# Constants, weights and the ones spread over an opening that starts one tile at a time; tiles six and seven normalised and transposed one body earlier

### What does this kernel compute?

```python
def attn(x):                     # 16 heads of 16
    q, k, v = x @ Wq.T, x @ Wk.T, x @ Wv.T
    scores = einsum(q, k) / 4    # causal mask, softmax
    return (softmax(scores) @ v) @ Wo.T + bo
def ffn(x):                      # hidden width 1024
    hidden = silu(x @ W1.T) * (x @ W3.T)
    return fwht(hidden) @ W2.T   # Walsh-Hadamard transform
x = x + layernorm(attn(layernorm(x)))
x = x + layernorm(ffn(layernorm(x)))
```

### Which lines change?

In the opening, tile 0 alone is transposed and projected first; the transposes of tile a + 1 stand between the two q/k products and the v product of tile a. Each projection weight has a semaphore of its own, and TensorE's first q/k product waits for the two q/k weights only, its first v product for the third. VectorE writes the ones of the first K buffer (only the 64 rows that need them), GpSimd those of the second after the power operations of all five early tiles. The copies and subtractions of Wo and its bias move from the end of the opening into body -1, step 4, and the bf16 constants are made by VectorE after tile 2's second q/k product. The load of W2 is issued ahead of tile 3's stores instead of behind them. In the bodies, tile 6 is normalised and transposed late in body 0 (it was early in body 1), tile 7 late in body 1 (it was early in body 2); their q, k and v products follow at the first steps of bodies 1 and 2. From tile 8 on all stays as it was.

```diff
+AHEAD = {(10, 1): ("lnT", 1)}
+TRANSPOSED = {(0, 1): ("qk", 0), (2, 0): ("qk", 1), (3, 1): ("v", 0), (1, 2): ("maxT", 1), (5, 2): ("maxT", 0)}
+EARLY_0 = Plan({**EARLY.uses, **AHEAD}, {}, FULL.places, {}, {})
+EARLY_1 = Plan({**TRANSPOSED, **AHEAD}, {}, FULL.places, {}, {})
+EARLY_2 = Plan(TRANSPOSED, {}, FULL.places, {}, {})
...
-FRONT = [("lnT", 0, 0), ("lnT", 0, 1)] + [use for a in range(4) for use in
-                                          ([("qk", 0, a), ("qk", 1, a), ("v", 0, a)] + [("lnT", 0, a + 2)] * (a < 2))]
-
-
-def plan_of(second, maxima, front, wo_stage):
-    if not (second or maxima):
-        return TAIL
-    return EARLY if not wo_stage else FULL if front else LATE
-
-
-def uses_of(second, maxima, front, wo_stage, ffn_stage):
-
-    has = {("maxT", 1): second, ("maxT", 0): maxima, "lnT": front, "qk": front, "v": front, "attn": wo_stage, "ln2T": wo_stage,
-           "ffn": ffn_stage, "down": ffn_stage}
-    uses = plan_of(second, maxima, front, wo_stage or ffn_stage).uses
-    return {u: at for at, u in uses.items() if has.get(u, has.get(u[0]))}
+FRONT = [("lnT", 0, 0)] + [use for a in range(4) for use in
+                           [("qk", 0, a), ("qk", 1, a)] + [("lnT", 0, a + 1)] * (a < 3) + [("v", 0, a)]]
...
+def plan_of(t):
+    if 0 <= t < 3:
+        return (EARLY_0, EARLY_1, EARLY_2)[t]
+    return EARLY if t < 4 else FULL if t <= 10 else LATE if t < NT else TAIL
+
+
+def uses_of(t):
+
+    has = {("maxT", 1): 0 <= t < NT, ("maxT", 0): t < NT - 1, "attn": 4 <= t <= 19, "ln2T": 4 <= t <= 19, "ffn": t >= 5, "down": t >= 5}
+    return {u: at for at, u in plan_of(t).uses.items() if has.get(u, has.get(u[0], True))}
...
-    return {"lnT": t + 5, "qk": t + 5, "v": t + 5, "maxT": t + 1 - j, "attn": t - 4, "ln2T": t - 4, "ffn": t - 5, "down": t - 5}[kind]
+    return {"lnT": t + 5 + j, "qk": t + 5, "v": t + 5, "maxT": t + 1 - j, "attn": t - 4, "ln2T": t - 4, "ffn": t - 5, "down": t - 5}[kind]
...
-                    sp.wait_ge(ones_set, t + 1)
+                    sp.wait_ge(ones_set[t], 2 - t)
...
-            for dst, src in ((raw_q, wqT), (raw_k, wkT)):
-                sp.dma_start(dst, src.rearrange("(k p) n -> p k n", p=P)).then_inc(proj_in, 16)
+            for n, (dst, src) in enumerate(((raw_q, wqT), (raw_k, wkT))):
+                sp.dma_start(dst, src.rearrange("(k p) n -> p k n", p=P)).then_inc(proj_in[n], 16)
             load_early(1)
-            sp.dma_start(raw_v, wvT.rearrange("(k p) n -> p k n", p=P)).then_inc(proj_in, 16)
+            sp.dma_start(raw_v, wvT.rearrange("(k p) n -> p k n", p=P)).then_inc(proj_in[2], 16)
...
             store_front(2, 0)
+            sp.dma_start(raw_w2, w2T.rearrange("(c p) n -> p c n", p=P)).then_inc(w2_in, 16)
             store_front(3, 0)
-            sp.dma_start(raw_w2, w2T.rearrange("(c p) n -> p c n", p=P)).then_inc(w2_in, 16)
...
-                if (kind, j, a) == ("qk", 0, 0):
-                    pe.wait_ge(hi_set, 3)
-                    pe.wait_ge(lo_set, 3)
+                if (kind, j, a) in (("qk", 0, 0), ("v", 0, 0)):
+                    n = 2 if kind == "qk" else 3
+                    pe.wait_ge(hi_set, n)
+                    pe.wait_ge(lo_set, n)
...
+            def late_weights():
+                act.wait_ge(rest_in, 64)
+                act.wait_ge(small_set, 1)
+                copy(bo_r[0][0:1, :], bo_row).then_inc(hi_set, 1)
+                copy(wo[0][:], raw_wo).then_inc(hi_set, 1)
...
                     if (t, s) == (-1, 4):
+                        late_weights()
                         hadamard_out()
...
-            act.wait_ge(proj_in, 48)
-            copy(wqk[0][:, :, 0:D], raw_q).then_inc(hi_set, 1)
-            copy(wqk[0][:, :, D:2 * D], raw_k).then_inc(hi_set, 1)
-            copy(wv[0][:], raw_v).then_inc(hi_set, 1)
+            for n, (dst, src) in enumerate(((wqk[0][:, :, 0:D], raw_q), (wqk[0][:, :, D:2 * D], raw_k), (wv[0][:], raw_v))):
+                act.wait_ge(proj_in[n], 16)
+                copy(dst, src).then_inc(hi_set, 1)
             for use in FRONT:
                 x_reader(*use, reused=False)
-            act.wait_ge(rest_in, 64)
-            act.wait_ge(small_set, 1)
-            copy(bo_r[0][0:1, :], bo_row).then_inc(hi_set, 1)
-            copy(wo[0][:], raw_wo).then_inc(hi_set, 1)
...
+                    if (t, s) == (-1, 4):
+                        split(3)
+                        split(4)
...
+                        if t in (0, 1) and (s, place) == (7, 0):
+                            front_stats(t + 6)
+                        if front and t not in (-1, 1, 2) and (s, place) == (1, 0):
                             front_stats(t + 5)
...
+                        if t in (0, 1) and (s, place) == (8, 1):
+                            front_ln(t + 6)
+                        if front and t not in (-1, 1, 2) and (s, place) == (1, 1):
                             front_ln(t + 5)
...
+            for rows in (slice(32, 64), slice(96, 128)):
+                nc.vector.memset(Ks[0][rows, :, :].bitcast(F32), 1.0).then_inc(ones_set[0], 1)
+            dve.wait_ge(x_in[0], 16)
+            front_stats(0, early=True)
+            front_ln(0, early=True)
             split(0)
-            early_ln(1)
             split(1)
-            split(2)
             for kind, j, a in FRONT:
+                if (kind, j) == ("qk", 0):
+                    dve.wait_ge(x_in[a + 1], 16)
+                    front_stats(a + 1, early=True)
                 x_reader(kind, j, a)
-                if (kind, j, a) == ("lnT", 0, 1):
-                    early_ln(2)
-                if kind == "qk" and j == 1 and a < 2:
-                    early_ln(a + 3)
-            split(3)
-            split(4)
-            nc.vector.tensor_copy(identB[:], identF[:]).then_inc(bf_set, 1)
-            nc.vector.tensor_scalar(maskB[:], upF, NEG, None, ALU.mult).then_inc(bf_set, 1)
+                if (kind, j) == ("qk", 0):
+                    front_ln(a + 1, early=True)
+                if (kind, j, a) == ("qk", 0, 0):
+                    split(2)
+                if (kind, j, a) == ("qk", 1, 2):
+                    dve.wait_ge(rest_in, 64)
+                    nc.vector.tensor_copy(identB[:], identF[:]).then_inc(bf_set, 1)
+                    nc.vector.tensor_scalar(maskB[:], upF, NEG, None, ALU.mult).then_inc(bf_set, 1)
...
+                    if t in (0, 1) and s == 8:
+                        rstd(0, a_ve, a_rs, t + 6)
+                    if front and t not in (-1, 1, 2) and s == 1:
                         rstd(0, a_ve, a_rs, t + 5)
...
-            rstd(0, a_ve, a_rs, 0)
+            for a in range(5):
+                rstd(0, a_ve, a_rs, a)
+            nc.gpsimd.memset(Ks[1][:].bitcast(F32), 1.0).then_inc(ones_set[1], 1)
             for i in range(2):
-                nc.gpsimd.memset(Ks[i][:].bitcast(F32), 1.0).then_inc(ones_set, 1)
-                if i == 0:
-                    rstd(0, a_ve, a_rs, 1)
-            rstd(0, a_ve, a_rs, 2)
-            for i in range(2):
-                nc.gpsimd.memset(Vg[i][:, :, :, DH:32], 1.0).then_inc(ones_set, 1)
-            for a in range(3, 5):
-                rstd(0, a_ve, a_rs, a)
+                nc.gpsimd.memset(Vg[i][:, :, :, DH:32], 1.0)
```

More of the change, by code:

```diff
@@ L197, in body @@
     def body(t, par, second, maxima, front, wo_stage, ffn_stage):
-        uses = uses_of(second, maxima, front, wo_stage, ffn_stage)
+        uses = uses_of(t)
         for s in range(NS):
@@ L342, in block @@
         rest_in = sem("rest_in")
-        proj_in = sem("proj_in")
+        proj_in = [sem(f"proj_in{n}") for n in range(3)]
         w2_in = sem("w2_in")
         w13_in = sem("w13_in")
-        small_set, ones_set = sem("small_set"), sem("ones_set")
+        small_set, ones_set = sem("small_set"), [sem(f"ones_set{n}") for n in range(2)]
         spare_set = sem("spare_set")
@@ L745, in body @@
             def body(t, par, second, maxima, front, wo_stage, ffn_stage):
-                uses, plan = uses_of(second, maxima, front, wo_stage, ffn_stage), plan_of(second, maxima, front, wo_stage)
+                uses, plan = uses_of(t), plan_of(t)
                 def use_half(s, place, i):
@@ L1050, in join_maxima, with split @@
                 minus_hi(mcat[:, c, :, 1, :], m0[:, :, q], mcat[:, c, :, 0, :]).then_inc(m_cat, 1)
+            def split(n):
+                dst, src, hi = ((wqk[1][:, :, 0:D], raw_q, wqk[0][:, :, 0:D]), (wqk[1][:, :, D:2 * D], raw_k, wqk[0][:, :, D:2 * D]),
+                                (wv[1][:], raw_v, wv[0][:]), (bo_r[1][0:1, :], bo_row, bo_r[0][0:1, :]),
+                                (wo[1][:], raw_wo, wo[0][:]))[n]
+                dve.wait_ge(hi_set, n + 1)
+                minus_hi(dst, src, hi).then_inc(lo_set, 1)
             def body(t, par, second, maxima, front, wo_stage, ffn_stage):
-                uses, plan = uses_of(second, maxima, front, wo_stage, ffn_stage), plan_of(second, maxima, front, wo_stage)
+                uses, plan = uses_of(t), plan_of(t)
```

(17 more changed lines are left out.)

### Where does the old version spend its time?

How to read it: one execution, slowest core, us unless ns; L and a number is a source line. 1 busy time by engine, 2 the same in 40 slices (tenths; PEclk the granted TensorE clock), 3 DMA queues, 4 the chain that set the end, 5 groups by cost and what they waited for, 6 DMA issues and landing times.

```text
span 942.7 us, 18837 instructions
## 1 busy us (share of the span) xinstructions
PE 875.6 (93%) x6928; PEld 590.2 (63%) x6928; DVE 642.0 (68%) x1304; ACT 525.0 (56%) x909; POOL 320.1 (34%) x534
## 2 busy tenths in 40 slices
PE   3899799998999999999999999999999999998996
PEld 3755254453556676766666676666565656688996
DVE  5667868668787676767776776767768685356653
ACT  2332655655756555655756555655657575744443
POOL 2006523123233333424232332433242333345444
PEclk9877989999999999999999999999999999999999
DMA  3637352343423332232323322222121222121100
GB/s 111 207 104 257 125 197 82 106 133 116 129 84 118 93 108 63 75 120 86 126 74 109 103 84 71 86 64 75 54 85 54 69 70 69 36 64 52 47 13 23
DMA packets 79309, 88.20 MB, mean 94 GB/s; under 512 B 12786, under 2 KB 61555, under 8 KB 79219
## 3 DMA queue, kind: packets, MB, share of 16 engines
q1 hardware_dynamic: 79218, 87.00, 29.2%
HBM read 48.43 MB, written 38.01 MB: 92 GB/s over the span
## 4 chain that ended last, share of the span: by engine, by line
PE 69%; DVE 12%; ACT 9%; issue 5%; POOL 3%; DMA 1%; SPq 1%; POOLq 0%; DVEq 0%; ACTq 0%
PE Rp L597 23%; PE Vp L730 13%; PE Rp L712 10%; PE Rp L674 8%; PE Rp L689 8%; ACT Pt L872 5%; DVE m L1037 5%; PE Rp L699 4%; ACT work L857 1%; DVE st L953 1%; POOL hh_lo L1173 1%; POOL rs L1145 1%; DVE work L965 1%; DVE work L1025 1%; DVE hw L1022 1%
## 5 line engine op out<-in xcount | busy, mean ns | idle before, releaser
L1037 DVE TENSOR_REDUCE m<-Rp 128x2 f32<-128x1024 f32 (+3 forms) x344 | 338.9, 1000 | 95.4 <-PE Rp L689 60.3
L872 ACT ACTIVATE Pt<-Rp 128x1024 f32<-128x1024 f32 (+2 forms) x352 | 292.3, 838 | 101.5 <-PE Rp L712 97.6
L730 PE MATMUL Vp<-Pt,Vg 128*32 128x512 f32 (+3 forms) x1536 | 171.2, 510 | 3.5 <-POOL Pt L1161 2.8
L712 PE MATMUL Rp<-Qs,Ks 50*128 50x512 f32 (+3 forms) x768 | 167.7, 441 | 6.2 <-DVE m L1037 3.4
L689 PE MATMUL Rp<-Ks,Qs 48*128 48x512 f32 (+3 forms) x768 | 148.4, 384 | 25.7 <-DVE m L1037 8.7
L712 PEld LDWEIGHTS Rp<-Qs,Ks 50*128 50x128 f32 x768 | 71.5, 186 | 149.2 <-issue 84.2
L1173 POOL TENSOR_TENSOR hh_lo<-work,hh_hi 128x256 fp32r<-128x256 f32 x128 | 93.6, 741 | 87.5 <-ACT hh_hi L801 87.3
L1022 DVE SCALAR_TENSOR_TENSOR hw<-work,Rp 128x256 f32<-128x256 f32 x128 | 53.8, 420 | 91.2 <-ACT work L842 80.2
L1158 POOL TENSOR_TENSOR spare_p<-spare_p 1x1 f32<-1x1 f32 x128 | 24.1, 188 | 265.4 <-ACT Pt L872 240.3
L597 PE MATMUL Rp<-nT_hi,w_hi 128*128 128x256 f32 x512 | 109.0, 294 | 0.0
L689 PEld LDWEIGHTS Rp<-Ks,Qs 48*128 48x128 f32 x768 | 75.7, 192 | 51.7 <-ACT Pt L872 21.9
(11 more groups left out here) (116 smaller groups left out, 1303.6 us busy)
## 6 DMA issues: line engine op xcount, KB each, us to landing
Qs<-qk_scratch SPq DMA_DIRECT2D x136, 96.0 KB, 2.3
Ks<-qk_scratch SPq DMA_DIRECT2D x136, 96.0 KB, 2.2
o_scratch<-On SPq DMA_DIRECT2D x32, 256.0 KB, 2.9
qk_scratch<-qk_hi SPq DMA_DIRECT2D x28, 256.0 KB, 3.2
qk_scratch<-qk_hi SPq DMA_DIRECT2D x12, 512.0 KB, 2.8
qk_scratch<-qk_lo SPq DMA_DIRECT2D x24, 256.0 KB, 3.2
work<-in_x SPq DMA_DIRECT2D x21, 256.0 KB, 2.9
work<-o_scratch SPq DMA_DIRECT2D x32, 128.0 KB
```

The lines of the kernel that those rows point to most:

```text
L712: mm = nc.tensor.matmul(pair("score", 2 * s + p, t)[:, half, at:at + n], Ks[par][lo:lo + 50, pp, kb * P:(kb + 1) * P], Qs[par][lo:lo + 50, ...
L730: mm = nc.tensor.matmul(Vp[32 * h:32 * h + 32, CH - n:CH], Vg[par][:, kb, h, :], Pt[:, s % 2, h, 0:n], start=(kb == 0), stop=(kb == 4 * c ...
L872: nc.scalar.activation(Pt[:, s % 2, 2 * p:2 * p + 2, 0:n], pair("score", 2 * s + p, t)[:, :, 0:n], ACT.Exp, scale=SCALE).then_inc(exp_done, 1)
L1037: nc.vector.tensor_reduce(dst[:, 2 * p:2 * p + 2], pair("max", k, t)[:, :, 0:w], AX.X, ALU.max, negate=True)\
```

### How fast was the old version?

| | |
|---|---|
| time, median of 3 | 945.15 us (945.1 to 950.38) |
| the profiled execution: its own time | 944.83 us |
| its span in the trace | 942.7 us |
| TensorE matmuls busy | 875.6 us (93%) |
| VectorE busy | 642.0 us (68%) |
| ScalarE busy | 525.0 us (56%) |
| GpSimd busy | 320.1 us (34%) |
| chain that ended last, by engine | PE 69%, DVE 12%, ACT 9%, issue 5%, POOL 3% |

### What was expected?

It took TensorE to set the opening's length from the first q/k product on, and loads, copies and subtractions before it. Gains of 8.2 us, less 2 given back, plus 2 from the bodies, made about 8.2: 937 us, within 931 to 942.

### Faster or slower?

Change in run time: -1.2%.

The changed kernel takes 933.83 us (median), the kernel before, run beside it, 945.37 us. The ratio is 0.9877, with a 95% interval of 0.9854 to 0.9900: 11.6 us shorter, and the interval reaches from 9.5 to 13.8 us. It has a span of 929.9 us, against 942.7 us, and a clock of 0.986, against 0.972; with 0.5 as the only lower level, an estimate is (1 - 0.986) x 929.9 / 0.5 = some 26 us at the lower level, against some 53 us before.

The account below looks back on a forecast made before the run.

Parts of the forecast that it names:

- The opening's first product comes 5.6 us earlier: Opening: TensorE's first q/k product needs tile 0 alone and starts at 12.3 us instead of 17.88 us, gaining 5.6 us.
- The constants made earlier take away a wait of 2.6 us: End of the opening: constants made before body -1 remove the 2.6 us that TensorE waits there.
- Two us are given back: Body -1: it needs q and k back from DRAM and W2 goes ahead of tile 3's stores, costing an estimated 2 us.
- Moving tiles 6 and 7 brings 2 us net: Bodies 0 to 2: VectorE's work moves by one body and products fill TensorE's waits for maxima, net gain 2 us.
- The cost in body 0: End of body 0: VectorE's statistics, scale and subtraction lengthen the tail by some 2 us.
- The join of the maxima: After body 0's tail: the 3.16 us join may fall behind GpSimd's 4.52 us subtraction and shrink.
- The way in which there would have been no gain: Body -1: stacked q and k arrive as late as before, VectorE's added tail is not won back; then 946 us.

### Why was the prediction right in time, and where its sum was wrong?

The prediction was 937 us, within 931 to 942; the time is 933.8 us, inside the range. It gave "within 1%" the larger chance (0.54 against 0.42 for faster by over 1%); the measured gain is 1.2%, so the outcome that it held less likely came. Its sum had four terms.

The main cause of the outcome is that TensorE no longer stands still at the end of the opening (where tiles 0 to 3 are projected) and has products to do at the heads of bodies 1 and 2 (stretches of attention), and that its clock is up where it was down before. With the work on Wo and the constants put back at the end of the opening, 5.9 us of the 11.6 us were lost; with the products of tiles 6 and 7 alone put back at their old steps, 5.4 us; each is some 3 us uncertain. The losses follow from the two experiments; the part of the clock in them is read from the traces. They add up to 11.3 us, but they are not independent parts: each was taken away with the rest in place, and in both profiles bodies 3 and 4, in which nothing was put back, were longer by 2.8 and 2.4 us as well, so that these count twice.

1. *The opening's first product comes 5.6 us earlier, because it needs tile 0 alone.* Its start was right (12.61 us; 12.3 us was forecast, 17.88 us before). That the whole opening moves up by as much, because TensorE alone sets its length from there on, was wrong: with the new order the transposes of tiles 2 and 3 each stand behind a copy (0.61 us), a subtraction (0.69 us) and a scaling (0.66 us), TensorE stood still for 1.7 us, and tile 1's transposes fell into the stretch. So the opening's products took 23.4 us instead of 20.6 us, and only some 2.5 us were left at their end.

2. *The constants made earlier take away a wait of 2.6 us.* The wait did go, but the term was mis-sized: with the work on Wo and the constants put back the time rose by 5.9 us (in the profiles, 5.2 us of that are there when body 0 starts), and the Hadamard products (in the middle of body -1, the stretch behind the opening) came 5.8 us later. In the kernel before, after those 2.6 us of standing still, TensorE had a granted clock of 0.52 (1.2 GHz of 2.4) for 10.2 us; after the change it had 1.00 there, and body -1 reached the Hadamard products 8.0 us earlier though it began only 5.2 us earlier. The prediction read the wait from the list of waits and did not look at the granted clock of the stretch behind it. The Trainium skill says of this in "TensorE: Matmul & The Clock Gate", section "What's actually happening", that the slow level is the default and that activity lifts it; the trace agrees in part, with 0.52 behind the idle stretch and 1.00 where the stretch is gone, but at the low level TensorE had a product in it for all of 10.20 us before the clock rose. Nor did every such wait cost twice: with the constants moved and the opening left as it was, TensorE stood still for 2.56 us for W2 and the clock stayed at 1.00.

3. *Two us are given back, because the load of W2 now goes ahead of tile 3's stores and holds the stacked q and k back.* The mechanism was right, the size too large. With the load put back behind the stores, the loads of the stacked K and Q were issued 4.1 us earlier; but the wait on them with W2 ahead was only 0.54 us, and the kernel took 932.27 us without it, no different within the intervals. A transfer did set a limit, but in another combination: with the constants moved and the opening left as it was, TensorE waited 2.56 us for W2 itself, and only 2.0 us were gained. With the early opening, which brings stores and W2 forward, no such wait was seen.

4. *Moving tiles 6 and 7 brings 2 us net.* Right in direction, too small. With that move alone the kernel was 4.2 us faster (ratio 0.9956, 0.9922 to 0.9989). In its profile bodies 0 to 2 together were 3.0 us shorter; 1.1 us more lay ahead of them, where nothing was moved, and where the low clock behind the wait for the constants lasted 6.8 us instead of 10.2 us. The cost in body 0 was 1.1 us, not 2 us. The join of the maxima did not get out of GpSimd's way, as the prediction held possible: it took 2.87 us inside a 4.57 us subtraction, 3.16 us before. "GPSIMD Engine Reference" of the Trainium skill, section "1. Specifications", has the two engines share their way into SBUF; the trace agrees, since the same join took 0.18 us in body 2, where no such subtraction ran beside it. The gain came from the products that fill TensorE at the heads of bodies 1 and 2: the granted clock was 0.87 instead of 0.74 at the beginning of body 1 and 1.00 instead of 0.87 at the head of body 2, and with the products at their old steps it was 0.74 and 0.87 again and 0.75 us were left of the 4.1 us that the two bodies had given back, though VectorE was as free.

So the first term fell short by some 3 us, the other three brought more than forecast, and the sum came out 3 us short by errors that partly cancelled: that the time lay in the range is in part luck. The way in which there would have been no gain, a wait for q and k in body -1, did show, but at 0.54 us.

What stays open: in the full change bodies 3 and 4, whose instructions were not moved, were 1.6 and 0.8 us shorter too, with a granted clock of 1.00 at their heads instead of 0.87. The same was seen with W2's load put back (body 3 36.33 us in both), but in none of the other kernels, the one before included: there body 3 took 37.80 to 37.92 us and body 4 40.58 to 41.26 us. Why the clock held there was not found out. Each of these lengths is from one execution; the four of the full change differ by up to 3.5 us in time and lie between 0.976 and 0.986 in mean clock, so whether each of them has this gain is not shown.

### What carries over to other kernels?

An idle stretch of TensorE can have two prices, the wait itself and a lower clock behind it: read the granted clock of the stretch that follows before you size the wait, here 2.6 us on the list and 5.9 us (some 3 us uncertain) in the time. The second price is not fixed: behind waits of nearly the same length the low clock lasted 10.2, 10.1 and 6.8 us, and once it did not come at all. Work that needs nothing but what is already there (a projection, a transpose) belongs where the engine would otherwise wait, even if that makes another engine busier earlier. And a part of a change that looks complete by itself may only pass the wait on to the next input: the constants alone gave 2.0 us, because W2 was not there yet.

### What did the runs show of the hardware that was not expected?

After 2.6 us without a product, TensorE was granted the lower clock for 10.2 us in the kernel before and for 10.1 us with the constants put back, although it had a product in it for all of that time. With tiles 6 and 7 moved and the opening left as it was, the same wait (2.59 us) was followed by 2.4 us at 1.00 and then by 6.8 us at 0.50. In the same place without the idle stretch the clock stayed at 1.00. It stayed there too behind 2.56 us without a product that TensorE spent waiting for W2, so the length of the wait does not tell its price.

A join of 128x16 elements, usually 0.17 us, took 2.82 to 3.18 us at the beginning of body 1, where it met GpSimd's subtraction of some 4.5 us, in all eight kernels; in the kernel after it began 1.73 us into that subtraction and ended at 109.46 us, the subtraction at 109.43 us.

Scaling a tile, two VectorE operations of 128x256 elements, took 2.18 and 2.17 us for tiles 0 and 1 in the kernel before, each beside 1.80 us in which GpSimd wrote ones; for the same tiles it took 0.74 and 0.73 us after the change, with GpSimd writing its share later. That of tile 1 stood in VectorE's list ahead of the first product, so a part of the 5.3 us by which this product came earlier may be owed to the moved writing; no run separates it.
